# Attention values projected as a transposed tile, with a new order of the output product

## The edit

In the 24 turns that prepare rows, the values are projected with the weights as the stationary operand, 256 rows moving, which gives them transposed. ScalarE copies them from PSUM to `vt`, TensorE turns them back with two transposes behind the scores of c = 1, and the high and low parts are then taken as before, later in each engine's order. The transposes of the next rows come behind the second half of the product with the values, and their scaling behind the exponentials. The output product comes behind the last transposes of the turn, in all turns. The first eight chunks of rows keep the old projection.

```diff
--- before.py
+++ after.py
@@ -132,6 +132,7 @@
         x_mm, vt_done, hT_hi_done, hT_lo_done = sem("x_mm"), sem("vt_done"), sem("hT_hi_done"), sem("hT_lo_done")
         k_mm, k_hi_done, k_lo_done = sem("k_mm"), sem("k_hi_done"), sem("k_lo_done")
         vq_mm, vq_hi_done, vq_lo_done = sem("vq_mm"), sem("vq_hi_done"), sem("vq_lo_done")
+        v_copied, v_mm = sem("v_copied"), sem("v_mm")
         s_mm, max_done, exp_done = sem("s_mm"), sem("max_done"), sem("exp_done")
         t_mm, t_hi, t_lo = sem("t_mm"), sem("t_hi"), sem("t_lo")
         den_done = sem("den_done")
@@ -366,6 +367,17 @@
                 act.activation(v_of(m)[0], two_tiles(vq_home(m)[:, 0:GQ]), ACT.Copy).then_inc(vq_hi_done, 1)
                 act.activation(q_of(m)[0], vq_home(m)[:, GQ:2 * GQ], ACT.Copy, scale=SCALE).then_inc(vq_hi_done, 1)
 
+            def turned_values_copy(m):
+                act.wait_ge(vq_mm, m + 1)
+                act.activation(vt[:, m % 2, 0:GQ], vq_home(m)[:, 0:GQ], ACT.Copy).then_inc(v_copied, 1)
+
+            def queries_high(m):
+                act.activation(q_of(m)[0], vq_home(m)[:, GQ:2 * GQ], ACT.Copy, scale=SCALE).then_inc(vq_hi_done, 1)
+
+            def values_high(m):
+                act.wait_ge(v_mm, m - NG + 1)
+                act.activation(v_of(m)[0], two_tiles(vq_home(m)[:, 0:GQ]), ACT.Copy).then_inc(vq_hi_done, 1)
+
             act.dma_start(cT[:], cT_in).then_inc(c_loaded, 16)
             wm = wmod.rearrange("(k p) n -> p k n", p=P)
             act.dma_start(wmod_sb[:, :, 0:2 * H], wm[:, :, 0:2 * H]).then_inc(cols_loaded, 16)
@@ -428,14 +440,17 @@
                 high(G, 0, 0, 0, 1)
                 high(G, 0, 0, 1, 1)
                 if has_m(m):
-                    values_queries_high(m)
+                    turned_values_copy(m)
+                    queries_high(m)
                 if G == 0:
                     modulation_row(1)
                 high(G, 0, 1, 0, 2)
+                exps(G, 1, 0)
+                if has_m(m):
+                    values_high(m)
+                exps(G, 1, 1)
                 if has_m(m + 1):
                     turned(m + 1)
-                exps(G, 1, 0)
-                exps(G, 1, 1)
                 if G >= 1:
                     output_high(G - 1)
                 high(G, 1, 0, 0, 1)
@@ -475,11 +490,22 @@
                     pe.wait_ge(x1_done, 2 * (m - NG) - 2)
                 project_rows(k_home(m), 1, m).then_inc(k_mm, 1)
 
+            def queries_turned_values(m):
+                pe.wait_ge(k_lo_done, m + 1)
+                out = vq_home(m)
+                project_rows(out[:, 0:GQ], 2, m)
+                project_rows(out[:, GQ:2 * GQ], 0, m).then_inc(vq_mm, 1)
+
+            def turn_values(m):
+                pe.wait_ge(v_copied, m - NG + 1)
+                pe.wait_ge(vq_lo_done, 2 * m + 1)
+                for t in range(2):
+                    mm = pe.transpose(vq_home(m)[:, P * t:P * t + P], vt[:, m % 2, P * t:P * t + P], ident[:])
+                mm.then_inc(v_mm, 1)
+
             def values_queries(m):
                 if 2 <= m < NG:
                     pe.wait_ge(vq_lo_done, 2 * m - 2)
-                if m >= NG:
-                    pe.wait_ge(k_lo_done, m + 1)
                 hi, lo = h_of(m)
                 out = vq_home(m)
                 for t in range(2):
@@ -591,21 +617,23 @@
                 turn(G, 0, 0)
                 scores(G, 1, 0)
                 if has_m(m):
-                    values_queries(m)
+                    queries_turned_values(m)
                 if G == 0:
                     modulation_row(1)
                 turn(G, 0, 1)
                 scores(G, 1, 1)
+                if has_m(m):
+                    turn_values(m)
+                if G >= 1:
+                    values(G - 1, 1)
                 if has_m(m + 1):
                     turn_rows(m + 1)
-                if G >= 1:
-                    values(G - 1, 1)
                 turn(G, 1, 0)
                 if G + 1 < ALL:
                     scores(G + 1, 0, 0)
+                turn(G, 1, 1)
                 if G >= 1:
                     project(G - 1)
-                turn(G, 1, 1)
                 if G + 1 < ALL:
                     scores(G + 1, 0, 1)
             values(ALL - 1, 0)
@@ -649,6 +677,18 @@
                 hi, lo = q_of(m)
                 dve.scalar_tensor_tensor(out=lo, in0=vq_home(m)[:, GQ:2 * GQ], scalar=SCALE, in1=hi.bitcast(F32),
                                          op0=ALU.mult, op1=ALU.subtract).then_inc(vq_lo_done, 1)
+
+            def queries_low(m):
+                dve.wait_ge(vq_hi_done, 2 * m + 1)
+                hi, lo = q_of(m)
+                dve.scalar_tensor_tensor(out=lo, in0=vq_home(m)[:, GQ:2 * GQ], scalar=SCALE, in1=hi.bitcast(F32),
+                                         op0=ALU.mult, op1=ALU.subtract).then_inc(vq_lo_done, 1)
+
+            def values_low(m):
+                dve.wait_ge(vq_hi_done, 2 * m + 2)
+                hi, lo = v_of(m)
+                dve.tensor_tensor(lo, two_tiles(vq_home(m)[:, 0:GQ]), hi.bitcast(F32),
+                                  ALU.subtract).then_inc(vq_lo_done, 1)
 
             statistics(0)
             dve.wait_ge(silu_c, 1)
@@ -759,9 +799,11 @@
                 low(G, 0, 0, 1, 1)
                 first_max(G, 1)
                 if has_m(m):
-                    values_queries_low(m)
+                    queries_low(m)
                 second_max(G, 1)
                 low(G, 0, 1, 0, 2)
+                if has_m(m):
+                    values_low(m)
                 if has_m(m + 3):
                     statistics(m + 3)
                 if G >= 1:
```

## The computation

```python
mod = (silu(c) @ wmod).reshape(4, 6, 1, -1)            # x is (4, 2048, 256), float32
sa, ca, ga, sb, cb, gb = (mod[:, i] for i in range(6))   # ga and gb are bounded away from 0
h = layernorm(x) * (1 + ca) + sa
q, k, v = h @ w_q, h @ w_k, h @ w_v                      # each 256 -> 128
A = softmax((q @ k.T) / sqrt(128))                       # per batch, 2048 x 2048
x = x + ga * (((A @ v) * head_dim_mask) @ w_o)           # 128 -> 256
h = layernorm(x) * (1 + cb) + sb
x = x + gb * (shared_ffn(h) + routed_ffn(h))             # 8 experts, top 2, widths 256 -> 512 -> 256
```

## Where the time went without the edit

| what | value |
|---|---|
| time, median of 3 | 1666.64 us |
| the profiled execution | 1664.57 us, span 1663.0 us |
| TensorE busy over the span | 1632.2 us (98%) |
| 250 to 450 us: TensorE / VectorE / ScalarE busy | 199.56 / 155.63 / 121.66 us |
| granted TensorE clock, 250 to 450 us | 1.00 |
| one turn, first product of the values with the probabilities to the next turn's | 400.78 to 419.47 us |
| queries of one turn, six products of 256 columns | 407.90 to 408.67 us |
| four transposes of the next rows, start to the start of what follows | 410.93 to 411.28 us |
| output product of one turn, six products of 256 columns | 416.49 to 417.19 us |

### Its profile

One profiled execution on the slowest core, in us unless ns is written; L12 is line 12 of the kernel. 1 busy time (PEld: TensorE's weight loads), 2 busy tenths in 40 slices (PEclk: granted clock), 3 DMA queues, 4 the chain that ended last, 5 costly groups with the idle time before them and its releaser, 6 DMA issues.

```text
span 1663.0 us, 35834 instructions
## 1 busy us (share of the span) xinstructions
PE 1632.2 (98%) x10891; PEld 1468.7 (88%) x10892; DVE 1077.8 (65%) x2600; ACT 814.6 (49%) x1595; POOL 618.5 (37%) x685
## 2 busy tenths in 40 slices
PE   8999999999999999999989999999999999999998
PEld 7799999999999987888878888888888888888887
DVE  7777787778778777888774444444444444444688
ACT  5565656566555545545443333333333333334554
POOL 2644346433523001466662333333333333332431
PEclk9999999999999999999999999999999999999999
DMA  3234433343344616122233223133223432111896
GB/s 128 83 115 140 133 128 115 124 135 129 115 145 147 224 43 222 60 93 83 92 113 109 65 88 96 55 118 112 83 79 111 123 105 79 56 52 51 201 252 162
DMA packets 110770, 189.83 MB, mean 114 GB/s; under 512 B 15124, under 2 KB 75156, under 8 KB 110424
## 3 DMA queue, kind: packets, MB, share of 16 engines
q1 hardware_dynamic: 81480, 125.40, 23.3%
q0 software_dynamic: 27808, 61.12, 13.0%
q10 hardware_dynamic: 1392, 2.10, 0.3%
HBM read 106.60 MB, written 81.97 MB: 113 GB/s over the span
## 4 chain that ended last, share of the span: by engine, by line
PE 57%; DVE 4%; ACT 1%; issue 0%; DVEq 0%; ACTq 0%
PE f_bank L845 33%; PE f_bank L31 5%; PE f_bank L33 5%; PE f_bank L32 5%; PE f_bank L835 5%; PE f_bank L827 3%; DVE f_prod L888 1%; DVE f_aT_lo L882 0%; DVE f_xT_lo L877 0%; ACT w_all L1220 0%; ACT more_rows L1220 0%; DVE w_all L1454 0%; DVE Z L1460 0%; DVE w_all L1425 0%; DVE more_rows L1425 0%
## 5 line engine op out<-in xcount | busy, mean ns | idle before, releaser
L845 PE MATMUL f_bank<-w_all,f_xT_hi 128*128 x1080 | 350.6, 405 | 0.8 <-issue 0.6
L888 DVE TENSOR_TENSOR f_prod<-f_silu_g,f_bank 128x512 f32<-128x512 f32 x199 | 136.7, 687 | 206.0 <-PE f_bank L845 205.7
L882 DVE TENSOR_TENSOR f_aT_lo<-f_bank,f_aT_hi 128x512 fp32r<-128x512 f32 x199 | 137.1, 689 | 159.0 <-ACT f_aT_hi L869 158.8
L845 PEld LDWEIGHTS f_bank<-w_all,f_xT_hi 128*128 128x128 f32 x1080 | 192.9, 188 | 38.8 <-issue 2.2
L1269 ACT ACTIVATE more_rows<-f_bank,score 128x256 f32<-128x256 f32 x135 | 64.2, 475 | 328.1 <-PE f_bank L33 326.3
L1180 POOL DMA_DIRECT2D more_rows<-x_rows x135 | 74.8, 554 | 379.9 <-PE f_bank L827 364.7
L845 PE MATMUL f_bank<-w_all,f_xT_lo 128*128 x540 | 212.8, 394 | 0.0
L869 ACT ACTIVATE f_aT_hi<-f_bank 128x512 fp32r<-128x512 f32 x199 | 118.0, 593 | 137.0 <-PE f_bank L835 137.0
L845 PE MATMUL f_bank<-w_shared,f_xT_hi 128*128 128x512 f32 x512 | 182.1, 432 | 0.0
L690 DVE TENSOR_REDUCE bmax<-s_pair 128x1 f32<-128x512 f32 (+1 forms) x192 | 166.4, 867 | 14.0 <-PE s_pair L33 10.8
L403 ACT ACTIVATE pT_hi<-t_pair 128x512 fp32r<-128x512 f32 (+1 forms) x192 | 135.7, 747 | 78.1 <-PE t_pair L549 76.5
(11 more groups left out here) (258 smaller groups left out, 4149.3 us busy)
## 6 DMA issues: line engine op xcount, KB each, us to landing
w_all<-w_parts SPq DMA_DIRECT2D x84, 256.0 KB, 2.7
more_rows<-x_rows POOLq DMA_DIRECT2D x135, 130.0 KB, 2.4
w_parts<-piece_hi SPq DMA_DIRECT2D x27, 512.0 KB, 2.6
w_parts<-piece_raw SPq DMA_DIRECT2D x27, 512.0 KB, 3.5
XS<-in_x SPq DMA_DIRECT2D x32, 256.0 KB, 3.0
XR<-in_x SPq DMA_DIRECT2D x32, 256.0 KB, 2.7
x<-XR SPq DMA_DIRECT2D x32, 256.0 KB, 4.4
Z<-x SPq DMA_DIRECT2D x4, 2048.0 KB, 11.1
```

Of the source, the lines that this page charges most:

```text
L845: mm = pe.matmul(out[:, 0:I], l, w, start=(c == 0 and k == 0), stop=(c == HC - 1 and k == 2))
L882: dve.tensor_tensor(flat(aT_lo, par), a_bank[:, 0:I], flat(aT_hi, par).bitcast(F32), ALU.subtract).then_inc(f.aT_lo_done, 1)
L888: dve.tensor_tensor(prod[:, par, :], silu_g[:, par, :], u_bank[:, 0:I], ALU.mult).then_inc(f.prod_done, 1)
```

## Timing with the edit

Slower: a run takes 0.64% more time than it did.

The changed kernel takes 1676.36 us (median of 9 runs, 1674.77 to 1680.79), beside 1666.79 us for the kernel before in the same comparison: ratio 1.0064, 95% interval 1.0054 to 1.0075. It is about 9.6 us slower. The profiled execution has a span of 1673.2 us at a granted clock of 0.997.

What follows compares the result with a forecast made beforehand. The prediction took TensorE to bound the turns where the change acts: a new 0.76 us wait less 0.42 us saved, 24 times, gives 8 us slower, with the eight last turns about neutral. It forecast 1674 us, range 1661 to 1681 us.

Steps and rivals of the forecast that it cites:

- TensorE sets the pace: In the turns where the change acts, TensorE is busy 199.56 of 200 us; a turn takes 18.69 us.
- A saving of 0.42 us a turn: TensorE's own work: twelve 128-column products out, six of 256 columns and two transposes in; 24 times, about 10 us.
- A chain of late work on ScalarE and VectorE: 1.02 us of scaling between exponentials and output's copy; VectorE's pair ends near 417.18 us, 0.32 us later.
- The output product no longer covers for it: Last transposes, reached at 416.07 us with the product behind them, end near 417.62: new wait of 0.76 us a turn.
- The sum: Over 24 turns, the new wait less TensorE's saving: 24 x (0.76 - 0.42) = 8 us slower.
- The last eight turns, called about neutral: The eight last turns have no scaling; moving their output product is about neutral.
- The strongest case for a faster kernel: Copies and subtractions keep up, last transposes meet no wait, 0.42 us are kept: 1657 us; faster by over 0.2%: 0.17.

## Looking back

### Why the prediction was right in its sum, and where a term was off

The main cause of the measured outcome is a new wait of 0.71 us once a turn on TensorE, ahead of the last transposes of the probabilities, against 0.30 us that the new projection saves it. The last transposes wait for the low parts that VectorE computes, and these come late because ScalarE scales the next rows ahead of the copies that VectorE needs. A steady turn of the first 24, read from output product to output product:

| kernel | one turn | feed-forward begins | time |
|---|---|---|---|
| before | 18.69 us | 625.17 us | 1666.7 us |
| changed | 19.10 us | 635.81 us | 1676.36 us |
| changed, output product back ahead of the transposes | 18.39 us | 621.26 us | 1660.45 us |
| before, output product behind the transposes | 18.74 us | 627.22 us | 1666.90 us |
| changed, scaling behind the first copies on ScalarE | 18.39 us | 622.88 us | 1662.62 us |
| changed, with the old projection | 19.38 us | 644.96 us | 1683.91 us |

The middle column is to be read with care, and the turns are the firmer evidence. The first transposes of the probabilities, ahead of which nothing was changed, start between 46.30 and 49.64 us in these six profiles (46.83 before, 46.30 in the changed kernel, 48.91 with the product put back), and the changed kernel's profile has 1.7 us of halved clock in its first turn.

**TensorE sets the pace, so work taken off it counts.** Right. With the wait removed in either way, the turn falls to 18.39 us, 0.30 below the kernel before, and the kernel is 4 to 6 us faster than before.

**A saving of 0.42 us a turn, from twelve narrow products replaced by six wide ones and two transposes.** This is the term that was mis-sized: it is 18.69 - 18.39 = 0.30 us. The forecast's own terms add up to 1.29 + 0.05 - 0.72 - 0.18 = 0.44 us, and not to 0.42. The projection gave what was forecast (values and queries 1.43 us instead of 2.06, so 0.63 against 0.62), and the two transposes back cost 0.14 us, and not 0.18. What was missed are the four transposes of the next rows. They were taken at the 0.35 us of their old place; in the new one they take 0.49 us to the next start (421.59 to 422.08), and start 0.04 us later than the pace asks (421.43 + 0.12 = 421.55). Part of that is the place: in the run with the old projection, in the same place and without a wait, they take 0.44 us. The rest the trace puts down to a wait for the low part of the values, which VectorE ends at 421.11 + 0.42 = 421.53; no run took this wait away alone. -0.63 + 0.14 + 0.14 + 0.04 gives -0.31.

The weight loads of the trace fit that. Before, the load for these transposes began at 410.70, 0.23 us ahead of the first transpose at 410.93; in the run with the old projection, behind the shorter products with the values, it began 0.10 us ahead (410.13 and 410.23); in the changed kernel load and transpose both begin at 421.59. The Trainium skill (TensorE: Matmul & The Clock Gate, Architectural detail: the array is 16× 32×32) says that TensorE's queue can pull weight loads ahead of products in flight, while ScalarE and VectorE work strictly in order. The trace agrees with both: the load begins ahead of its transpose where no wait holds it, and ScalarE's copies (404.11) do not pass the scaling (403.19).

**A chain of late work on ScalarE and VectorE.** Right, link by link: from the start of the next rows' transposes to the end of VectorE's pair the prediction had 417.18 - 413.44 = 3.74 us, and the trace has 406.30 - 402.50 = 3.80. Counted from the turn's first product with the values, the pair ends 425.40 - 408.95 = 16.45 us into the turn, instead of 416.86 - 400.78 = 16.08: 0.37 us later, where 0.32 was forecast. ScalarE's scaling of the next rows, 1.02 us, sits between the exponentials and the copies that the last transposes need. Moved behind those copies, with TensorE's program left alone, it takes the kernel from 1676.36 to 1662.62 us.

The scaling's length can be compared too. The Trainium skill (ScalarE: Activation LUTs, What ACT_TABLE_LOAD costs) gives 186 ns + 0.833 ns an element for an activation, about 93 ns more for each operand of one value per partition, and an overlap of about 93 ns back to back. For two activations of 256 columns with scale and bias that makes an estimate of 2 x 0.585 - 0.093 = 1.08 us; the trace has 1.02, near it and a little shorter.

**The output product no longer covers for it.** Right as to the wait and nearly as to its size, but not as to its place. A wait of 0.76 us was forecast and 0.71 measured. The forecast let the first half of the transposes run and put the whole wait ahead of the second; 0.59 us of it stand ahead of the first half, which waits for VectorE's first subtraction (ended at 405.70), and only 0.12 between the halves. The second half cannot begin before the second subtraction ends in either case, so the total comes out nearly alike. The product's six steps of 0.12 us used to stand where the wait stands now. Put back there, the kernel takes 1660.45 us. Moved alone, in the kernel before, it costs 0.05 us a turn and the time is 1666.90 us: neither move hurts much without the other, each uses up the slack that the other leaves. In the changed kernel each of them alone, undone, brings all 0.71 us back.

**The sum.** 24 x (0.76 - 0.42) = 8 us was forecast and 9.6 us measured. Both terms of a turn were read too large, the wait by 0.05 us and the saving by 0.12, and the two errors partly cancel: 24 x (0.71 - 0.30) is 9.8 us. That this comes so near is in part luck. The wait stands in 22 turns, since the first has no output product and the 24th no scaling; with 0.06 us in each of the last eight turns, 22 x 0.71 - 24 x 0.30 + 8 x 0.06 = 8.9 us. From the first transposes of the probabilities to the feed-forward phase the profiles give 578.34 us before and 589.51 after, 11.2 us more, or 9.5 without the 1.7 us of halved clock. The 0.6 us between 8.9 and 9.5 are not traced step by step.

**The last eight turns, called about neutral.** Nearly: they take 15.53 us instead of 15.47. Their last transposes are reached just too early for the second half of VectorE's pair, which ends at 531.70 in one of them, and take 0.86 us to the next start (531.30 to 532.16) instead of 0.79.

**The first turn, which the prediction leaves out.** No product with the values stands between the transposes of the values and those of the next rows there, so the next rows wait 2.73 us for the low part of the values, where the kernel before waited 2.21 us a little later, for the exponentials. Little comes of it: with the output product in its old place, the way from the first transposes of the probabilities to the first output product takes 31.93 us, and 31.88 before. In the changed kernel's profile TensorE's granted clock fell to 0.50 behind that wait, from 57.97 to 61.39 us, which cost about 1.7 us (half of 3.42, an estimate); with the product in its old place the same wait was followed by no fall. Whether it fell in the changed kernel's other executions no trace shows.

**The strongest case for a faster kernel, 1657 us if the last transposes met no wait.** With the wait gone the kernel took 1660.45 us: that case is real, it was only not this kernel. Of the 3.5 us between them, 2.9 are the 0.12 us a turn of the saving.

### What to carry to other kernels

On an engine that is always busy, a product that comes between the scores and a step that waits for other engines is cover for that wait. Before moving it, compare the time when the step is reached with the time when what it needs is done, after all the moves of the change together. Do it for each part of the step that waits by itself: here the second half of the last transposes was reached at about 417.59 us and what it needs was done at 416.86, a slack of 0.73 us. The moved product took 0.70 us of cover away, the shorter projection brought the step 0.30 us closer, and the scaling made the work it needs 0.37 us late: 0.64 us too much by this estimate, and a wait of 0.71 us measured. And when an operation with slack (the scaling of rows that are used a turn later) joins the queue of a helper engine, it belongs behind the operations that the busy engine waits for soonest.

### What the runs showed of the hardware that had not been expected

- Four float32 transposes took 0.35 us to the next start behind scores of 512 columns (410.93 to 411.28), 0.44 us behind products of 256 columns in the kernel with the old projection (410.23 to 410.67), and 0.49 us where a wait ended right ahead of them (421.59 to 422.08). The place of the four transposes changed their price by 0.09 us, and a wait ahead of them went with 0.05 more, all at a granted clock of 1.00.
- Behind transposes the first product of 256 columns takes 0.20 us to the next start instead of 0.12 (418.62 to 418.82), and the first of 512 columns 0.32 instead of 0.23.
- The granted clock does not fall behind every long wait. Behind waits of 2.73 us (ended at 57.34) and 2.72 us (ended at 59.95), in the same place of two kernels, it fell to 0.50 in the one and stayed at 1.00 in the other. At 0.50 a product of 512 columns took 0.43 us to the next start (59.83 to 60.26) instead of 0.23.
- The busy time of TensorE over the page hardly shows the wait: 1632.2 us before and 1632.5 us after over the whole page. In the stretch from 250 to 450 us it is 199.56 before and 195.12 after.
